# Mish gate on ScalarE and shorter row numbers in the token stage of a decoder layer

## The chip, the cores and the metric

The kernel runs on one core of one Trainium2 chip. The metric is the time of one launch in device microseconds (us), lower is better. In the profile PE is TensorE's matmul stream, PEld its weight loads, DVE is VectorE, ACT is ScalarE, POOL is GpSimd and SP is SyncE.

## What is computed

One decoder layer over 64 sequences of 64 tokens with 256 features: 4096 tokens, or 32 tiles of 128. Three blocks, each behind a layer norm and with a residual:

```python
# 1: retention, 4 heads; the part around the gate
ret = (ret - mean) / jnp.sqrt(var + EPS)          # per sequence and head
ret = ret * gn_weight[None, :, None, None] + gn_bias[None, :, None, None]
g = x @ wg.T
mish = g * jnp.tanh(jax.nn.softplus(g))
return mish * y @ wo.T
# 2: attention over the 16 heads of one token
score = jnp.einsum('bshd,bsgd->bshg', Q, K)
weight = jax.nn.softmax(score, axis=-1)
attn = jnp.einsum('bshg,bsgd->bshd', weight, V).reshape(bs, sl, nf)
# 3: 16 experts, the 4 best of each token, and a shared one
probs = jax.nn.softmax(logits.astype(jnp.float32), axis=-1)
top_w, top_i = jax.lax.top_k(probs, K)
act = jax.nn.silu(g) * u
routed = jnp.einsum('te,tei,eih->th', routing_weight, act, wd)
shared = jax.nn.silu(x @ sg) * (x @ su) @ sd
```

The gate's tanh(softplus(g)) is a rational function of e = exp(g). Before, it is n/(n + 2) with n = e(e + 2). After, it is 1 - 2/(1 + (1 + e)^2), the same value. Both limit g to 18 ahead of the exponential.

## The kernel before, in words

The work has two stages. The **token stage** takes the 32 tiles through five pipeline stages. One step of every engine's program works on five tiles: T[0] is in the retention's projections, T[1] in the retention, T[2] in the attention's queries and scores, T[3] in its softmax and product with the values, T[4] in the routing and the shared expert. There are 36 steps (32 tiles and 4 to drain); in 29 of them both T[1] and T[4] hold a tile. Each engine's `step` function is a list written by hand, and that list is the order in which the engine runs; an engine that waits holds everything behind it. The **expert stage** then takes 144 tiles of gathered rows through the experts; the change doesn't touch it.

The steps that the prediction follows, from the routing of tile T[4]:

- PE computes `logits` into `bank[3]`. DVE takes the maximum (`route_max`, tile `neg_max`), ACT the exponential (`route_exp`), and DVE goes through `top_rec`, `top_prob` (tile `row`), `top_max`, `top_index`, `top_pick` (tile `pick`) and `top_chosen` (tile `chosen`): the four experts of each token as zeros and ones.
- PE's `ranks` counts, for each token and expert, the tokens ahead of it in this tile, and the tile's total. DVE adds the running row number `row_base` (`rows_place`, `rows_pick`), picks the four (`pick_row`), sums them (`rows_sum`) and writes them as integers (`rows_out`, tile `row_u`). GpSimd's `scatter` then sends the rows out.
- PE's `ret_scores` for T[1] needs the same `bank[3]` and so waits for `rows_out`.

Between these DVE does the work of other tiles: `gate_n` of T[1] (tile `n_g`) right behind `route_max`, and `a_sum` of T[3] (tile `attn`). POOL computes the products of T[3] in four calls of `values` (tile `av`): the first as soon as ACT's `soft_exp` (tile `prob`) is there, the second and third behind a small step of the layer norm of T[2] (`ln_scale`), which itself waits for DVE's `ln_eps` (tile `var_eps`), a place ahead of `top_pick`.

The gate of T[1] takes turns between the engines: `gate_min` (DVE, from PSUM), `gate_exp` (ACT), `gate_n` (DVE, n = e(e + 2)), a logarithm and an exponential for the reciprocal (`gate_rec`, ACT), `tanh_part` (POOL, n times reciprocal), `gate_mish` (DVE, times g).

Of the kernel before, what the change touches and what calls it, by code (L numbers as in the profile page):

```python
# [28 lines left out]
EPS = 1e-5  # L29

# [24 lines left out]
def constants():  # L55
# [29 lines left out]
    small[:, 40] = 1.0  # L85
    small[:, 57] = TOKENS + np.arange(P)
# [6 lines left out]
def build(nc, io, out, rows_dram):  # L93
    with ExitStack() as ctx:
# [29 lines left out]
        one = small[0:E, 40:41]  # L124
# [41 lines left out]
        moments = sb("moments", [P, 8])  # L166
# [5 lines left out]
        gm = sb("gm", [P, D])  # L172
# [4 lines left out]
        th_g = sb("th_g", [P, D])  # L177
# [24 lines left out]
        row_of = sb("row_of", [P, E])  # L202
        pick_row = sb("pick_row", [P, TOPK, E])
        row_f = sb("row_f", [P, TOPK])
# [22 lines left out]
        def carve(t, widths):  # L227
# [14 lines left out]
        two = sb("two", [P, 1])  # L242
# [9 lines left out]
            gvar_out gaff_out y_out gm_out eg_out ng_out rec_out th_out mish_out my_out wo_ps x1_out  # L252
            q_ps kv_ps kv_out prod_out score_out sub_out prob_out psum_out prec_out
            av_out attn_out attnn_out aT_ps aT_sb xo_ps x2_out
            logit_ps expl_out lmax_out chosen_out rank_ps rows_out
# [148 lines left out]
        def _(pl):  # L404
# [33 lines left out]
            def tanh_part(T):  # L438
                pl.wait_ge(S["rec_out"], T.t + 1)
                past(pl, S["mish_out"], T.t)  # L440
                nc.gpsimd.tensor_tensor(th_g[:, :], n_g[:, :], rec_g[:, :], ALU.mult).then_inc(S["th_out"], 1)

# [25 lines left out]
            def step(n, c):  # L468
# [8 lines left out]
                at(T[1], tanh_part)  # L477
# [50 lines left out]
        def _(act):  # L528
# [34 lines left out]

            def gate_exp(T):
                act.wait_ge(S["gm_out"], T.t + 1)
                past(act, S["ng_out"], T.t)
                nc.scalar.activation(e_g[:, :], gm[:, :], ACT.Exp).then_inc(S["eg_out"], 1)  # L567

            def gate_rec(T):

                act.wait_ge(S["ng_out"], T.t + 1)
                nc.scalar.activation(ln_g[:, :], n_g[:, :], ACT.Ln, bias=two[:, 0:1]).then_inc(S["achain"], 1)
                act.wait_ge(S["achain"], T.t + 1)
                past(act, S["th_out"], T.t)
                nc.scalar.activation(rec_g[:, :], ln_g[:, :], ACT.Exp, scale=-1.0).then_inc(S["rec_out"], 1)
# [69 lines left out]
            def step(n, c):  # L645
                T = stage_tiles(n, c)
                at(T[4], copy_t, xT3[:, :, :], S["xT3_ps"], S["xT3_sb"])
                at(T[3], soft_exp)
                at(T[1], gate_exp)
                at(T[2], residual1)  # L650
                at(T[4], route_exp)
                at(T[4], shared_silu)
# [64 lines left out]
        def _(pe):  # L717
# [77 lines left out]
            def ranks(T):  # L795

                pe.wait_ge(S["chosen_out"], T.t + 1)
                mm(bank[3][:, 0:E], before[:, :], chosen[:, :], start=True, stop=True)
# [176 lines left out]
        def _(dve):  # L975
# [23 lines left out]
            link(v.memset(two[:, :], 2.0))  # L999
# [93 lines left out]
            def gate_min(T):  # L1093
                dve.wait_ge(S["g_ps"], T.t + 1)
# [261 lines left out]
```

## Time and profile before

| what | value |
|---|---|
| median of 3 runs | 1661.16 us (1658.45 to 1666.89) |
| profiled execution, first to last instruction (its own time is not shown apart from this span) | 1653.5 us |
| busy PE / DVE / POOL / ACT over the span | 75% / 62% / 58% / 38% |
| token stage, about 37 to 1116 us, granted clock 0.81 | PE busy 808 us, DVE 911, POOL 685, ACT 483 |
| expert stage, about 1116 to 1653 us, granted clock 0.93 | PE busy 421 us, DVE 103, POOL 273, ACT 143 |

The busy shares are means over two stages with different limits. The granted clock is TensorE's, 1 for its full 2.4 GHz. A matmul instruction in float32 shows as two records in the trace.

### The profile page before, as it was taken

To read this page: it belongs to the slowest core of one execution; us is meant where nothing else is said; L and a number is where in the kernel's file an instruction comes from. 1 tells how busy PE (TensorE), PEld (TensorE's weight loads), DVE (VectorE), ACT (ScalarE), POOL (GpSimd) and SP (SyncE) were. 2 spreads that over 40 slices of the span, in tenths; PEclk is the share of its full clock that TensorE was granted. 3 is DMA by queue.
4 is the path that set the end of the run, shared out by engine and by line. 5 is a ranking of instruction groups with operands and counts; after the bars stand their busy time and mean duration, and the time that the engine had idled before them with its cause. 6 is when DMAs were issued, how large, how long until landed. Compare 5 with 4: busy or idle time off the path is not lost.

```text
span 1653.5 us, 27548 instructions
## 1 busy us (share of the span) xinstructions
PE 1240.2 (75%) x5538; PEld 851.1 (51%) x5539; DVE 1026.8 (62%) x1956; ACT 635.1 (38%) x2066; POOL 962.0 (58%) x1116
## 2 busy tenths in 40 slices
PE   3677777777877787787778777556888888887883
PEld 3455555555555565455556555434555555555551
DVE  3689888889889888989888898741221212222220
ACT  2345444544444454445444544312222222222220
POOL 1456665666666666666666676543555555555553
PEclk9879877978878878879787888758998999999996
DMA  5000111101101101011011012024444444444442
GB/s 178 13 24 30 37 36 40 42 23 49 40 29 36 53 25 40 30 46 42 23 46 43 30 37 63 30 65 90 79 76 79 79 76 78 78 79 75 77 80 29
DMA packets 73687, 88.00 MB, mean 53 GB/s; under 512 B 10195, under 2 KB 64691, under 8 KB 73654
## 3 DMA queue, kind: packets, MB, share of 16 engines
q0 software_dynamic: 27168, 37.05, 13.2%
q1 hardware_dynamic: 45334, 49.45, 10.6%
q10 hardware_dynamic: 1152, 1.12, 0.2%
q8 instruction: 14, 0.23, 0.1%
q14 instruction: 19, 0.16, 0.0%
HBM read 41.75 MB, written 45.83 MB: 53 GB/s over the span
## 4 chain that ended last, share of the span: by engine, by line
PE 35%; issue 17%; DVE 17%; DMA 14%; POOLq 8%; ACT 5%; POOL 3%; SPq 1%; DVEq 0%; ACTq 0%
DMA out_x<-av,token 13%; POOLq L497 5%; PE bank L768 4%; PE bank L742 4%; DVE pick_row L1175 3%; PE bank L804 3%; PE bank L791 3%; ACT ret_terms L592 3%; PE bank L734 3%; PE bank L831 3%; DVE row_u L1185 3%; PE bank L805 3%; DVE attn L1074 2%; PE bank L837 2%; POOLq L487 2%
## 5 line engine op out<-in xcount | busy, mean ns | idle before, releaser
L435 POOL TENSOR_TENSOR av<-prob,kv 128x1024 f32<-128x1024 f32 x128 | 360.3, 2827 | 97.8 <-DVE attn L1074 57.1
L500 POOL DMA_INDIRECT out_x<-av,token x144 | 225.1, 1563 | 250.2 <-issue 128.0
L1289 DVE COPY av<-bank 88x256 f32<-88x256 f32 x144 | 60.6, 421 | 350.0 <-PE bank L933 350.0
L925 PE MATMUL bank<-w_gu,prod 128*128 x576 | 214.1, 496 | 47.7 <-ACT prod L683 37.2
L695 ACT ACTIVATE av<-bank,weight 128x256 f32<-128x256 f32 x144 | 68.2, 473 | 360.5 <-DMA out_x<-av,token 357.4
L925 PEld LDWEIGHTS bank<-w_gu,prod 128*128 128x128 f32 x576 | 107.0, 198 | 116.4 <-issue 84.2
L465 POOL DMA_INDIRECT expert_rows<-row,row_u x128 | 129.0, 1008 | 52.1 <-issue 44.3
L415 POOL TENSOR_TENSOR rstd<-var_eps,small 128x1 f32<-128x1 f32 x96 | 52.3, 544 | 180.1 <-DVE var_eps L1032 180.1
L1074 DVE TENSOR_REDUCE attn<-av 128x64 f32<-128x1024 f32 x128 | 154.4, 1207 | 3.8 <-POOL av L435 3.8
L1041 DVE TENSOR_TENSOR prod<-bank,kv 128x1024 f32<-128x1024 f32 x128 | 154.6, 1208 | 3.0 <-ACT kv L537 2.6
L940 PE MATMUL bank<-w_d,av 88*128 x576 | 153.6, 390 | 3.6 <-ACT av L695 3.6
L1047 DVE TENSOR_REDUCE scores<-prod 128x64 f32<-128x1024 f32 x128 | 155.1, 1212 | 0.1
L490 POOL CAST token<-prod 128x1 uint32<-128x1 f32 x144 | 105.8, 734 | 9.7 <-DMA prod<-expert_rows 9.7
L940 PEld LDWEIGHTS bank<-w_d,av 88*128 88x128 f32 x576 | 101.4, 196 | 13.1 <-issue 4.0
L491 POOL COPY weight<-prod 128x1 f32 x144 | 104.7, 727 | 0.0
L626 ACT ACTIVATE x<-bank 128x256 f32<-128x256 f32 x32 | 12.3, 383 | 234.6 <-PE bank L742 234.6
L804 PE MATMUL bank<-q_rot,qk_rot 128*128 128x512 f32 x64 | 61.6, 1063 | 54.1 <-DVE row_u L1185 51.8
L915 PE MATMUL bank<-ident,prod 128*128 128x128 f32 x288 | 61.0, 295 | 53.4 <-issue 33.0
L915 PEld LDWEIGHTS bank<-ident,prod 128*128 128x128 f32 x288 | 32.5, 147 | 124.9 <-issue 122.7
L1284 DVE TENSOR_TENSOR av<-bank,prod 128x176 f32<-128x176 f32 x144 | 48.1, 334 | 65.3 <-ACT prod L688 63.8
L768 PEld LDWEIGHTS bank<-xT,w_qk 128*128 128x128 f32 x512 | 81.9, 241 | 7.7 <-issue 1.9
L1102 DVE SCALAR_TENSOR_TENSOR n_g<-e_g 128x256 f32<-128x256 f32 x32 | 79.8, 2493 | 2.3 <-ACT e_g L567 1.8
(166 smaller groups left out, 2754.3 us busy)
## 6 DMA issues: line engine op xcount, KB each, us to landing
prod<-expert_rows SPq DMA_DIRECT2D x144, 136.5 KB, 2.1
w_gu<-in_w_gu SPq DMA_DIRECT2D x16, 352.0 KB
xin<-in_x SPq DMA_DIRECT2D x32, 128.0 KB, 2.0
ctx_t<-in_ctx_t SPq DMA_DIRECT2D x32, 128.0 KB, 2.1
out_x<-x SPq DMA_DIRECT2D x32, 128.0 KB, 1.7
expert_rows<-padding SPq DMA_DIRECT2D x24, 136.5 KB, 4.0
w_d<-in_w_d SPq DMA_DIRECT2D x16, 176.0 KB
out_x<-av,token POOLq DMA_INDIRECT x144
```

The lines of the kernel that those rows point to most:

```text
L435: nc.gpsimd.tensor_tensor(o, pr.unsqueeze(2).to_broadcast([P, QH, XD, XH]), vv.unsqueeze(1).to_broadcast([P, QH, XD, XH]), ALU.mult).then_ ...
L465: pl.indirect_dma_start(rows_dram, bass.IndirectOffsetOnAxis(ap=row_u[T.p][:, k:k + 1], axis=0), row3[T.p][:, :], None).then_inc(scat_done ...
L490: nc.gpsimd.tensor_copy(token[b][:, :], xe[b][:, D + E:RW])
L491: nc.gpsimd.tensor_copy(weight[b][:, :], xe[b][:, bass.ds(e + D, 1)]).then_inc(S["meta_out"], 1)
L500: pl.indirect_dma_start(out, bass.IndirectOffsetOnAxis(ap=token[b][:, :], axis=0), ye[b % 2], None, compute_op=ALU.add).then_inc(add_done[ ...
L768: last = mm(bank[1][:, f * P:(f + 1) * P], w_qk[:, k, f, :], xT1[:, k, :], start=(k == 0), stop=(k == KC - 1))
L804: mm(bank[3][:, :], qk_rot[:, 1, :], q_rot[:, :, :].rearrange("p h t -> p (h t)"), start=True, stop=False)
L925: last = mm(bank[2 + p][:, 0:2 * INNER], xeT[p][:, k, :], w_gu[:, bass.ds(e, 1), k, :].rearrange("p e n -> p (e n)"), start=(k == 0), stop ...
L940: last = mm(bank[6 + p][:, 0:D], aeT[p][:, k, :], w_d[:, bass.ds(e, 1), k, :].rearrange("p e n -> p (e n)"), start=(k == 0), stop=(k == 1))
L1041: v.tensor_tensor(prod[:, q % 2, :].rearrange("p (h g d) -> p h g d", h=QH, g=XH), qq.unsqueeze(2).to_broadcast([P, QH, XH, XD]), kk.unsqu ...
L1047: v.tensor_reduce(scores[:, q * QH * XH:(q + 1) * QH * XH], prod[:, q % 2, :].rearrange("p (a d) -> p a d", d=XD), AX_X, ALU.add).then_inc ...
L1074: v.tensor_reduce(attn[:, q * QH * XD:(q + 1) * QH * XD], av[:, q % 2, :].rearrange("p (a g) -> p a g", g=XH), AX_X, ALU.add).then_inc(S[" ...
```

## The change

The gate stays on ACT for five operations in a row: a relu of 18 - g, an exponential of 18 minus that, a square of e + 1, a logarithm of that plus 1, and the exponential of its negative, 1/(1 + (1 + e)^2). DVE then makes (reciprocal - 1/2) times g in one operation, and the factor -2 that is left over goes into the group norm's weight and bias, once, ahead of the loop. `gate_min` and `gate_n` on DVE and `tanh_part` on POOL are gone. In `ranks` a third matmul adds `row_base` through the identity, so that `rows_place` goes; `pick_row` reads PSUM, and the sum over the four writes integers itself, so that the separate conversion goes. The group norm's variance is made from PSUM and not from a copy; the copy keeps 4 of its 8 columns.

```diff
-            def tanh_part(T):
-                pl.wait_ge(S["rec_out"], T.t + 1)
-                past(pl, S["mish_out"], T.t)
-                nc.gpsimd.tensor_tensor(th_g[:, :], n_g[:, :], rec_g[:, :], ALU.mult).then_inc(S["th_out"], 1)
...
-                at(T[1], tanh_part)
...
+            def gate_relu(T):
+                act.wait_ge(S["g_ps"], T.t + 1)
+                nc.scalar.activation(r_g[:, :], bank[4][:, 0:D], ACT.Relu, bias=gate_max, scale=-1.0).then_inc(S["relu_out"], 1)
+
             def gate_exp(T):
-                act.wait_ge(S["gm_out"], T.t + 1)
-                past(act, S["ng_out"], T.t)
-                nc.scalar.activation(e_g[:, :], gm[:, :], ACT.Exp).then_inc(S["eg_out"], 1)
+                act.wait_ge(S["relu_out"], T.t + 1)
+                nc.scalar.activation(e_g[:, :], r_g[:, :], ACT.Exp, bias=gate_max, scale=-1.0).then_inc(S["eg_out"], 1)
+
+            def gate_square(T):
+                act.wait_ge(S["eg_out"], T.t + 1)
+                nc.scalar.activation(n_g[:, :], e_g[:, :], ACT.Square, bias=gate_one).then_inc(S["sq_out"], 1)
+
+            def gate_ln(T):
+                act.wait_ge(S["sq_out"], T.t + 1)
+                nc.scalar.activation(ln_g[:, :], n_g[:, :], ACT.Ln, bias=gate_one).then_inc(S["achain"], 1)
 
             def gate_rec(T):
 
-                act.wait_ge(S["ng_out"], T.t + 1)
-                nc.scalar.activation(ln_g[:, :], n_g[:, :], ACT.Ln, bias=two[:, 0:1]).then_inc(S["achain"], 1)
                 act.wait_ge(S["achain"], T.t + 1)
-                past(act, S["th_out"], T.t)
+                past(act, S["mish_out"], T.t)
                 nc.scalar.activation(rec_g[:, :], ln_g[:, :], ACT.Exp, scale=-1.0).then_inc(S["rec_out"], 1)
...
                 at(T[4], copy_t, xT3[:, :, :], S["xT3_ps"], S["xT3_sb"])
+                at(T[1], gate_relu)
                 at(T[3], soft_exp)
                 at(T[1], gate_exp)
                 at(T[2], residual1)
+                at(T[1], gate_square)
                 at(T[4], route_exp)
+                at(T[1], gate_ln)
                 at(T[4], shared_silu)
...
             def ranks(T):
 
                 pe.wait_ge(S["chosen_out"], T.t + 1)
-                mm(bank[3][:, 0:E], before[:, :], chosen[:, :], start=True, stop=True)
+                past(pe, S["base_out"], T.t)
+                mm(bank[3][:, 0:E], before[:, :], chosen[:, :], start=True, stop=False)
+                mm(bank[3][:, 0:E], ident[:, :], row_base[:, :], start=False, stop=True)
                 mm(bank[3][:, E:2 * E], ones[:, :], chosen[:, :], start=True, stop=True).then_inc(S["rank_ps"], 1)
...
-            link(v.memset(two[:, :], 2.0))
+            link(v.tensor_scalar(gn_w[:, :], gn_w[:, :], -2.0, None, ALU.mult))
+            link(v.tensor_scalar(gn_b[:, :], gn_b[:, :], -2.0, None, ALU.mult))
...
-            def gate_min(T):
-                dve.wait_ge(S["g_ps"], T.t + 1)
-                past(dve, S["eg_out"], T.t)
-                v.tensor_scalar(gm[:, :], bank[4][:, 0:D], 18.0, None, ALU.min).then_inc(S["gm_out"], 1)
-
-            def gate_n(T):
-
-                dve.wait_ge(S["eg_out"], T.t + 1)
-                past(dve, S["th_out"], T.t)
-                v.scalar_tensor_tensor(out=n_g[:, :], in0=e_g[:, :], scalar=2.0, in1=e_g[:, :], op0=ALU.add,
-                                       op1=ALU.mult).then_inc(S["ng_out"], 1)
-
             def gate_mish(T):
-                dve.wait_ge(S["th_out"], T.t + 1)
+
+                dve.wait_ge(S["rec_out"], T.t + 1)
                 past(dve, S["my_out"], T.t)
-                v.tensor_tensor(mish[:, :], bank[4][:, 0:D], th_g[:, :], ALU.mult).then_inc(S["mish_out"], 1)
+                v.scalar_tensor_tensor(out=mish[:, :], in0=rec_g[:, :], scalar=-0.5, in1=bank[4][:, 0:D], op0=ALU.add,
+                                       op1=ALU.mult).then_inc(S["mish_out"], 1)
...
-                v.tensor_copy(moments[:, :], bank[3][:, 0:8]).then_inc(c, 1)
+                v.tensor_copy(moments[:, :], bank[3][:, 0:4]).then_inc(c, 1)
...
-                v.scalar_tensor_tensor(out=neg_msq[:, :], in0=moments[:, 0:4], scalar=-1.0, in1=moments[:, 0:4],
+                v.scalar_tensor_tensor(out=neg_msq[:, :], in0=bank[3][:, 0:4], scalar=-1.0, in1=moments[:, 0:4],
...
-                v.scalar_tensor_tensor(out=gvar[:, :], in0=moments[:, 4:8], scalar=EPS, in1=neg_msq[:, :],
+                v.scalar_tensor_tensor(out=gvar[:, :], in0=bank[3][:, 4:8], scalar=EPS, in1=neg_msq[:, :],
...
-            def rows_place(T):
+            def rows_pick(T):
+
                 dve.wait_ge(S["rank_ps"], T.t + 1)
-                v.tensor_tensor(row_of[:, :], bank[3][:, 0:E], row_base[:, :], ALU.add).then_inc(rows, 1)
-
-            def rows_pick(T):
-                dve.wait_ge(rows, 4 * T.t + 1)
-                v.tensor_tensor(row_base[:, :], bank[3][:, E:2 * E], row_base[:, :], ALU.add).then_inc(rows, 1)
-                v.tensor_tensor(pick_row[:, :, :], pick[:, :, :], row_of[:, :].unsqueeze(1).to_broadcast([P, TOPK, E]),
+                v.tensor_tensor(pick_row[:, :, :], pick[:, :, :], bank[3][:, 0:E].unsqueeze(1).to_broadcast([P, TOPK, E]),
                                 ALU.mult).then_inc(rows, 1)
-
-            def rows_sum(T):
-                dve.wait_ge(rows, 4 * T.t + 3)
-                v.tensor_reduce(row_f[:, :], pick_row[:, :, :], AX_X, ALU.add).then_inc(rows, 1)
+                v.tensor_tensor(row_base[:, :], bank[3][:, E:2 * E], row_base[:, :], ALU.add).then_inc(S["base_out"], 1)
 
             def rows_out(T):
                 past(dve, scat_done[T.p], 16 * TOPK * T.half)
-                dve.wait_ge(rows, 4 * T.t + 4)
-                v.tensor_copy(row_u[T.p][:, :], row_f[:, :]).then_inc(S["rows_out"], 1)
+                dve.wait_ge(rows, T.t + 1)
+                dve.wait_ge(S["base_out"], T.t + 1)
+                with nc.allow_low_precision(reason="row numbers, whole and small"):
+                    v.tensor_reduce(row_u[T.p][:, :], pick_row[:, :, :], AX_X, ALU.add).then_inc(S["rows_out"], 1)
...
                 at(T[4], route_max)
-                at(T[1], gate_n)
                 at(T[2], ln2_stats)
...
                 at(T[4], top_chosen)
                 at(T[3], a_sum, 0)
-                at(T[4], rows_place)
                 at(T[4], rows_pick)
-                at(T[4], rows_sum)
                 at(T[0], ln1_stats)
                 at(T[0], ln_mean, 0)
                 at(T[4], rows_out)
...
                 at(T[2], soft_sub)
-                at(T[0], gate_min)
```

On DVE in the first step with all of them (the routing of tile 0), before, from the maximum to the first of T[3]'s sums; `stats`, `mv` and `var_eps` belong to the layer norm of T[2], `n_g` to the gate of T[1]:

```order
L1134 TENSOR_REDUCE neg_max<-bank 128x1
L1102 SCALAR_TENSOR_TENSOR n_g<-e_g 128x256
L1011 BN_STATS stats<-x 128x6
L1141 RECIPROCAL rec_l<-sum_l 128x1
L1028 BN_AGGR mv<-stats 128x2
L1145 TENSOR_SCALAR row<-exp_l,rec_l 128x16
L1146 COPY row<-token_no 128x1
```

And after the change, at the same place:

```order
L1131 TENSOR_REDUCE neg_max<-bank 128x1
L1018 BN_STATS stats<-x 128x6
L1138 RECIPROCAL rec_l<-sum_l 128x1
L1035 BN_AGGR mv<-stats 128x2
L1142 TENSOR_SCALAR row<-exp_l,rec_l 128x16
L1143 COPY row<-token_no 128x1
```

`n_g` is gone from between the maximum and the statistics; `row` is what `top_prob` writes. Further down the same step of DVE, before, from `chosen` to the row numbers:

```order
L1164 TENSOR_REDUCE chosen<-pick 128x16
L1074 TENSOR_REDUCE attn<-av 128x64
L1170 TENSOR_TENSOR row_of<-bank,row_base 128x16
L1174 TENSOR_TENSOR row_base<-bank,row_base 128x16
L1175 TENSOR_TENSOR pick_row<-pick,row_of 128x64
L1180 TENSOR_REDUCE row_f<-pick_row 128x4
L1011 BN_STATS stats<-xin 128x6
L1028 BN_AGGR mv<-stats 128x2
L1185 CAST row_u<-row_f 128x4
```

And after:

```order
L1161 TENSOR_REDUCE chosen<-pick 128x16
L1081 TENSOR_REDUCE attn<-av 128x64
L1168 TENSOR_TENSOR pick_row<-pick,bank 128x64
L1170 TENSOR_TENSOR row_base<-bank,row_base 128x16
L1018 BN_STATS stats<-xin 128x6
L1035 BN_AGGR mv<-stats 128x2
L1177 TENSOR_REDUCE row_u<-pick_row 128x4
```

`row_of` and the cast are gone, `pick_row` takes its second operand from PSUM, and the sum moves to where the cast stood. On ACT in the same step, before (`xT` is the copy of T[4]'s turned input, `x` the residual of T[2], `sh_s` the shared expert's silu):

```order
L532 ACTIVATE xT<-bank 128x256
L631 ACTIVATE prob<-score_sub 128x256
L567 ACTIVATE e_g<-gm 128x256
L616 ACTIVATE x<-bank 128x256
L541 ACTIVATE exp_l,sum_l<-bank,neg_max 128x16
L580 ACT_TABLE_LOAD
L580 ACTIVATE sh_s<-bank 128x256
```

And after:

```order
L524 ACTIVATE xT<-bank 128x256
L558 ACTIVATE r_g<-bank,small 128x256
L632 ACTIVATE prob<-score_sub 128x256
L562 ACTIVATE e_g<-r_g,small 128x256
L617 ACTIVATE x<-bank 128x256
L566 ACTIVATE n_g<-e_g,small 128x256
L533 ACTIVATE exp_l,sum_l<-bank,neg_max 128x16
L570 ACTIVATE ln_g<-n_g,small 128x256
L581 ACT_TABLE_LOAD
L581 ACTIVATE sh_s<-bank 128x256
```

The relu stands ahead of `prob`, the square ahead of the routing's exponential, and the logarithm, which stood later in the step, ahead of the table load of silu. No table load is added.

## Rows read from the trace of the kernel before

**Rows 1.** Busy time by stretch: the token stage and the expert stage.

```profile
core 0: us, PE busy (x) PEld busy (x) DVE busy (x) ACT busy (x) POOL busy (x), PEclk, DMA share, GB/s
37.00:1116.00 1079.00, 808.23 (x3756) 572.73 (x3756) 911.07 (x1640) 482.96 (x1599) 684.71 (x669) 0.81 0.12 37
1116.00:1653.00 537.00, 421.04 (x1728) 269.97 (x1728) 102.92 (x288) 143.29 (x433) 272.93 (x433) 0.93 0.47 75
```

**Rows 2.** Who waited for whom: us in total, times, longest us.

```profile
PE bank L798 <- DVE chosen L1164: 53.2, 30, 2.6
PE bank L804 <- DVE row_u L1185: 51.8, 29, 2.3
```

**Rows 3.** Busy time of four steps in a row, columns as in rows 1.

```profile
423.38:455.00 31.62, 23.69 (x120) 16.55 (x120) 28.43 (x51) 15.08 (x51) 21.30 (x22) 0.89 0.14 47
455.00:488.71 33.71, 27.12 (x121) 18.85 (x121) 28.68 (x52) 15.44 (x52) 21.72 (x22) 0.75 0.08 28
...
sum 129.66, PE 99.84 PEld 71.69 DVE 114.72 ACT 61.21 POOL 85.73; mean PE 24.96 PEld 17.92 DVE 28.68 ACT 15.30 POOL 21.43
```

**Rows 4.** The chain of waits inside one step: start, us on the chain, what.

```profile
553.24 2.44 issue
...
559.35 2.14 DVE pick_row L1175
...
562.51 1.67 DVE row_u L1185
```

**Rows 5.** The same step in order of time, all engines: start, us.

```profile
552.03 0.42 ACT L631 ACTIVATE prob<-score_sub 128x256 f32<-128x256 f32 x1
...
552.34 0.42 ACT L567 ACTIVATE e_g<-gm 128x256 f32<-128x256 f32 x1
...
552.64 2.83 POOL L435 TENSOR_TENSOR av<-prob,kv 128x1024 f32<-128x1024 f32 x1 [1.20 <-ACT prob L631]
...
552.97 0.17 DVE L1134 TENSOR_REDUCE neg_max<-bank 128x1 f32<-128x16 f32 x1 [0.92 <-PE bank L760]
553.16 2.59 DVE L1102 SCALAR_TENSOR_TENSOR n_g<-e_g 128x256 f32<-128x256 f32 x1
...
556.36 0.24 DVE L1145 TENSOR_SCALAR row<-exp_l,rec_l 128x16 f32<-128x16 f32 x1
...
557.38 0.13 DVE L1032 TENSOR_SCALAR var_eps<-mv 128x1 f32<-128x1 f32 x1
...
557.80 0.21 DVE L1164 TENSOR_REDUCE chosen<-pick 128x16 bf16<-128x64 f32 x1
...
558.16 0.17 PE L798 MATMUL bank<-chosen,before 128*128 128x16 bf16 x1 [1.77 <-DVE chosen L1164]
...
558.56 5.58 POOL L435 TENSOR_TENSOR av<-prob,kv 128x1024 f32<-128x1024 f32 x2
...
564.22 1.22 PE L804 MATMUL bank<-q_rot,qk_rot 128*128 128x512 f32 x1 [2.26 <-DVE row_u L1185]
```

**Rows 6.** The last steps of the token stage, where T[1] has no tile and no `n_g` stands.

```profile
1049.73 2.35 DVE L1185 CAST row_u<-row_f 128x4 uint32<-128x4 f32 x1
...
1070.65 5.55 POOL L435 TENSOR_TENSOR av<-prob,kv 128x1024 f32<-128x1024 f32 x2 [2.30 <-ACT prob L631]
...
1072.26 1.21 DVE L1145 TENSOR_SCALAR row<-exp_l,rec_l 128x16 f32<-128x16 f32 x1
...
1074.38 1.91 DVE L1158 TENSOR_TENSOR pick<-small,idx 128x64 f32<-128x64 f32 x1
...
1077.91 2.81 DVE L1175 TENSOR_TENSOR pick_row<-pick,row_of 128x64 f32<-128x64 f32 x1
```

**Rows 7.** Groups of instructions by line and shape: busy us, mean ns, idle before.

```profile
L1074 DVE TENSOR_REDUCE attn<-av 128x64 f32<-128x1024 f32 x128 | 154.4, 1207 | 3.8 <-POOL av L435 3.8
L1041 DVE TENSOR_TENSOR prod<-bank,kv 128x1024 f32<-128x1024 f32 x128 | 154.6, 1208 | 3.0 <-ACT kv L537 2.6 <-PE bank L738 0.4
...
L826 PE MATMUL bank<-sums,head_mean 128*128 128x8 f32 x64 | 14.2, 294 | 65.8 <-ACT ret_terms L592 65.8
```

More of the change, by code:

```diff
@@ L29 @@
 EPS = 1e-5
+GATE_MAX = 18.0
 XB = 4
@@ L85, in constants @@
     small[:, 40] = 1.0
+    small[:, 41] = GATE_MAX
     small[:, 57] = TOKENS + np.arange(P)
@@ L123, in build @@
         expert_no, region0, minus_half, eye3 = small[:, 0:16], small[:, 16:32], small[:, 32:36], small[0:3, 36:39]
-        one = small[0:E, 40:41]
+        one, gate_one, gate_max = small[0:E, 40:41], small[:, 40:41], small[:, 41:42]
         gn_w = sb("gn_w", [P, 4])
@@ L165, in build @@
         sums = sb("sums", [P, 8])
-        moments = sb("moments", [P, 8])
+        moments = sb("moments", [P, 4])
         neg_msq = sb("neg_msq", [P, 4])
@@ L171, in build @@
         gshift = sb("gshift", [P, 4])
-        gm = sb("gm", [P, D])
+        r_g = sb("r_g", [P, D])
         e_g = sb("e_g", [P, D])
@@ L176, in build @@
         rec_g = sb("rec_g", [P, D])
-        th_g = sb("th_g", [P, D])
         mish = sb("mish", [P, D])
@@ L201, in build @@
         row_base = sb("row_base", [P, E])
-        row_of = sb("row_of", [P, E])
         pick_row = sb("pick_row", [P, TOPK, E])
-        row_f = sb("row_f", [P, TOPK])
         row_u = pair("row_u", [P, TOPK], U32)
@@ L241, in build @@
         token = [sb(f"token{b}", [P, 1], U32) for b in range(XB)]
-        two = sb("two", [P, 1])
         bank = [ctx.enter_context(nc.psum_tensor(f"bank{b}", [P, 512], F32)) for b in range(8)]
@@ L251, in build @@
             qk_ps pv_ps g_ps rot_parts rot_out qrot_out pass_out v_out sc_ps att_out ret_ps sums_out stat_ps
-            gvar_out gaff_out y_out gm_out eg_out ng_out rec_out th_out mish_out my_out wo_ps x1_out
+            gvar_out gaff_out y_out relu_out eg_out sq_out rec_out mish_out my_out wo_ps x1_out
             q_ps kv_ps kv_out prod_out score_out sub_out prob_out psum_out prec_out
             av_out attn_out attnn_out aT_ps aT_sb xo_ps x2_out
-            logit_ps expl_out lmax_out chosen_out rank_ps rows_out
+            logit_ps expl_out lmax_out chosen_out rank_ps base_out rows_out
             sg_ps su_ps shs_out sha_out shd_ps xall_out chain pchain achain ln_chain0 ln_chain1 ln_chain2
```

## The prediction

> **What bounds the kernel now.** I read the busy time by stretch first. The token stage takes 1079 us of the span, and no engine fills it: DVE is busy 911 us, PE 808 us at a granted clock of 0.81, POOL 685, ACT 483 [rows 1]. The change touches this stage alone; the expert stage (537 us) keeps its time. So the token stage is a chain of waits, and one step of it is worth looking at closely. Four steps in a row take 129.66 us, 32.4 us each [rows 3], and the pattern repeats after four.
>
> The list of waits says what PE, the busiest engine that is not held by itself, waits for inside a step: 53.2 us in 30 waits for `chosen` and 51.8 us in 29 waits for `row_u` [rows 2], 1.77 and 1.79 us each. Both are DVE's. The chain of waits shows what DVE does in that time: 2.44 us of "issue" inside `n_g`, 2.14 us in `pick_row`, 1.67 us in `row_u` [rows 4].
>
> These three do little work. `n_g` handles 256 elements in 2.59 us, while `chosen`, a reduction over as many inputs as `pick_row` has, takes 0.21 us [rows 5]. The step in order of time shows why. `n_g` runs from 553.16 to 555.75, and POOL's first product ends at 552.64 + 2.83 = 555.47. POOL's next two run from 558.56 to 564.14 without a gap, so the first of them ends at about 561.4: `pick_row`, from 559.35, ends at 561.5. The second ends at 564.14, and `row_u`, from 562.51, ends at 564.2 [rows 4, 5]. Each of the three ends when a product of POOL ends. They are being held, and not by data. Other DVE work isn't: the reductions of `av` and the products with an operand in PSUM (`prod`) take 1207 and 1208 ns on average over 128 of each, many of them beside a product of POOL [rows 7]. What the three have in common is that all they read and write is in SBUF, either with two inputs or as a copy. That also tells what the new forms cost: `pick_row` with one operand in PSUM, a reduction that writes integers, and `mish` with g in PSUM are of the kinds that aren't held.
>
> **The change part by part**, in the step of [rows 5], and then for a step in general. The times below 560 us are where a thing would fall if the step began at the same place.
>
> `n_g` goes, and DVE comes to `top_prob` (`row`) earlier. It needs the exponential of the routing, which ACT now issues behind a relu and a square. ACT's starts lie 0.31 us apart (552.03, 552.34), so that is about 0.6 us, and `top_prob` could start near 554.3. But this is a tensor-scalar operation from SBUF to SBUF over 16 elements, and in the trace it has always come after POOL's first product, behind `n_g` (0.24 us). Only one row shows it beside a product: in the next to last step, where T[1] has no tile, it takes 1.21 us, from 1072.26 to 1073.47, and POOL's first of two products ends there (1070.65 + 5.55/2 = 1073.43) [rows 6]. So I expect the hold to move from `n_g` to `top_prob`. The product itself starts 0.31 us later, since the relu stands ahead of `prob`: it ends at 555.78, and `top_prob` just behind it at 555.81, against 556.60 before. `chosen` follows 1.41 us behind as before. **First term: -0.79 us** at `ranks`.
>
> The Trainium skill, "SBUF — State Buffer", section "SBUF: two separate sides", states the rule behind this: a port pair is shared by VectorE and GpSimd as an exclusive lock, taken by a VectorE operation in a two-port mode or with two SBUF inputs, and whoever comes first keeps it for the whole instruction. By that rule removing `n_g` alone would give back only what `top_prob` doesn't wait for, as the row at 1072.26 has it; a reader who left the lock out would count the whole 1.77 us of the wait.
>
> The next candidate for the hold is `pick`, with two SBUF inputs; in the same last step it took 1.91 us beside the second product [rows 6]. In a full step POOL stands still before that, since its second product comes behind a layer norm step that waits for `var_eps`. `var_eps` starts at 557.38 and the second product at 558.56, 1.18 us later; `pick` stands right behind `var_eps` on DVE and `chosen`, two places on, ends at 558.01 [rows 5]. That order and that distance stay. I count nothing.
>
> The third matmul in `ranks`: float32, 16 columns. The nearest rows are the float32 matmul of 8 columns, two records of 294 ns each [rows 7], and the bf16 one of 0.17 us [rows 5]. Between 0.17 and 0.59 us; I take, as the **second term, +0.30 us** of PE's time. DVE doesn't see it, because a sum over `av` of 1.2 us stands between `chosen` and `pick_row`.
>
> `row_u`: from the end of `chosen` (558.01) to the end of `row_u` (564.18) it is 6.17 us. `pick_row` gives back about 1.9 (2.14 to the 0.21 of `chosen`), the cast 1.67, `row_of` about 0.2. That leaves 2.4 us behind a `chosen` that ends at 557.22, so `row_u` is there at about 559.6. PE before was done with what stands ahead of `ret_scores` at 564.22 - 2.26 = 561.96; now at 561.96 - 0.79 + 0.30 = 561.5. So it no longer waits for `row_u`, with 1.9 us to spare; even if the new reduction were held to the end of the second product (561.4 - 0.8), that would be in time. **Third term: -1.79 us**, the mean of the wait.
>
> Is anything else late then? ACT's copies of the rotated queries run beside PE's query matmuls and end with them. DVE's work between `row_u` and the end of the retention starts 4 us or so earlier, PE's 2.3 us, so DVE is no later for PE than before. POOL's products start with the same `var_eps` and move by the same 0.8 us. The other gate operations lie in slack: `gate_min` (DVE waits 0.92 us for PE just behind it [rows 5]), the product on POOL, the logarithm, which moves to an earlier place on ACT. The variance from PSUM shortens a DVE operation that PE doesn't wait for. Each would cost what it saves now, some tenths, if that cover were gone; I count 0.
>
> **PE's own speed.** PE's busy time in a step isn't fixed: 23.69 us in the step with a granted clock of 0.89, 27.12 us in that with 0.75, 24.96 us on average, for the same 120 matmuls [rows 3]. After the 2.26 us of waiting for `row_u`, the one shown matmul of `ret_scores` takes 1.22 us [rows 5]. With 2.3 us less waiting in each step I expect steps like the best: bounds 0 and 23.69 - 24.96 = -1.27, and since one wait of about 1 us for `chosen` and those later in the step stay, I take **-0.90 us**.
>
> **Sum:** -0.79 + 0.30 - 1.79 - 0.90 = -3.18 us a step. In 29 steps both T[1] and T[4] hold a tile: -92 us. In the last three steps `row_u` (2.35 us) and `pick_row` (2.81) are held too [rows 6], partly beside other waits: -3 us, between 0 and -5. Two scalings of four numbers ahead of the loop fall into the loading of the weights. The span goes from 1653.5 to 1558.5 us. The median of the runs is 7.7 us above the span, so 1661.2 - 95 = 1566 us.
>
> **The rivals.**
> - *`top_prob` isn't held* beside a product in the full steps. Then `chosen` comes ahead of PE, the whole 1.77 us go: -1.77 + 0.30 - 1.79 - 0.90 = -4.16, 29 times and 3: 1537 us. Against it stands the 1.21 us [rows 6]; for it, that it's one row.
> - *Less comes of it:* PE's clock stays as it is, the third matmul costs 0.59 us and a third of the `row_u` wait turns into waits for ACT's copies, on which more has been put: -0.79 + 0.59 - 1.2 = -1.4 a step, 1620 us. ACT's 15 us of 32 busy [rows 3] speak against it.
> - *Slower: `pick` is held by POOL's second product.* Were it held to the end in every step (2.8 us), `chosen` would come at 559.9, PE would wait 3.6 us there in place of 1.77, which eats all that `row_u` gives, and the clock would stay at the 0.75 of the worst step: +2.16 of PE's time, about +2.0 a step, 1720 us. It decides from the point at which `pick` starts later than 1.18 us after `var_eps`; it stands directly behind it.
> - *No change:* the products of POOL move so that the hold falls on another operation with the same sum. I see none that is long enough.
>
> **How the numbers follow.** The forecast 0.56 (1540 to 1592 us with its own bounds), `top_prob` free 0.12, less 0.24, slower 0.03, no change 0.05. The range of 1530 to 1622 us leaves out the last two and the edges of the others. Runs of this kernel differ by about 0.5%, so that is what a measurement can tell: faster by over 0.5% 0.92, within 0.05, slower 0.03.
>
> **What would show it.** In the profile of the changed kernel: `row` (`top_prob`) takes about 1.2 to 1.5 us and ends with POOL's first product, `pick_row` and the new `row_u` take 0.2 to 0.25 us, PE's wait for `chosen` falls to about 1 us, that for `row_u` is gone from the list, steps take about 29.2 us, and the granted clock of the token stage is above 0.81. It is wrong if `row` takes 0.24 us, if `mish`, `pick_row` or `row_u` are held by POOL, or if PE waits for something new ahead of `ret_scores`.

## The result, and the profile after

The changed kernel takes 1506.36 us (median of 4 runs, 1503.21 to 1508.55), the kernel before in the same runs 1661.76 us: a ratio of 0.906, 95% interval 0.904 to 0.908, 155 us less. The forecast was 1566 us, in a range of 1530 to 1622: the direction holds, but the gain is 155 us where 95 were forecast, and the time lies below the range.

The gain is in the token stage. The busy time by stretch, columns as in [rows 1], with the token stage of the changed kernel and the expert stage behind it:

```profile
37.00:962.00 925.00, 733.12 (x3824) 536.52 (x3824) 731.89 (x1516) 509.39 (x1679) 659.13 (x635) 0.89 0.13 42
962.00:1506.00 544.00, 422.15 (x1728) 270.85 (x1728) 102.48 (x290) 143.56 (x433) 274.72 (x435) 0.92 0.47 77
```

The token stage is 154 us shorter, 925 us for 1079, and its granted clock is 0.89 for 0.81 [rows 1]. PE's busy time fell by 75 us, although the program has 64 more records of matmuls. In the list of waits the wait for `row_u` [rows 2] is gone. The wait ahead of `ranks` is left in each of the 29 full steps, at 1.0 to 1.2 us where it was 1.6 to 1.8: 18 cases in all are put down to `chosen` (one of them, of 2.7 us, stands behind the full steps) and 12 to "issue". The largest sum inside a step is that for ACT's sums, which the kernel before had as well:

```profile
PE bank L832 <- ACT ret_terms L593: 65.6, 32, 2.1
...
PE bank L803 <- DVE chosen L1161: 21.4, 18, 2.7
...
PE bank L803 <- issue: 12.2, 12, 1.0
```

Two steps in order of time, each from one routing's maximum to the next, against those of [rows 3]:

```profile
346.24:373.54 27.30, 22.22 (x122) 16.26 (x122) 22.68 (x47) 16.11 (x54) 20.65 (x21) 0.94 0.10 35
...
483.32:511.88 28.56, 23.46 (x122) 17.67 (x122) 22.87 (x47) 16.10 (x54) 20.65 (x20) 0.88 0.16 52
```

Over twelve steps in a row the granted clock is 0.94 in eight and 0.88 in four, so the lower of now is about the best of before (0.89).

The hold did what the forecast said. The routing in order of time, against [rows 5]: start, us, engine, line, operation.

```profile
373.54 2.84 POOL L433 TENSOR_TENSOR av<-prob,kv 128x1024 f32<-128x1024 f32 x1 [1.53 <-ACT prob L632]
373.54 0.17 DVE L1131 TENSOR_REDUCE neg_max<-bank 128x1 f32<-128x16 f32 x1 [1.26 <-PE bank L764]
...
374.95 1.46 DVE L1142 TENSOR_SCALAR row<-exp_l,rec_l 128x16 f32<-128x16 f32 x1
...
377.62 0.22 DVE L1161 TENSOR_REDUCE chosen<-pick 128x16 bf16<-128x64 f32 x1
...
378.08 0.18 PE L803 MATMUL bank<-chosen,before 128*128 128x16 bf16 x1 [1.11 <-DVE chosen L1161]
...
378.11 0.37 PE L804 MATMUL bank<-row_base,ident 128*128 128x16 f32 x2
...
378.36 1.57 PE L818 MATMUL bank<-xT,w_su 128*128 128x128 f32 x12
378.38 5.65 POOL L433 TENSOR_TENSOR av<-prob,kv 128x1024 f32<-128x1024 f32 x2
...
378.88 0.21 DVE L1168 TENSOR_TENSOR pick_row<-pick,bank 128x64 f32<-128x64 f32 x1
...
379.87 0.22 DVE L1177 TENSOR_REDUCE row_u<-pick_row 128x4 uint32<-128x64 f32 x1
...
381.97 0.70 PE L810 MATMUL bank<-q_rot,qk_rot 128*128 128x512 f32 x1
```

`row` (`top_prob`) takes 1.46 us and ends at 376.41, just behind POOL's first product (376.38). `pick_row` and `row_u` take 0.2 us with POOL's products running beside them. `row_u` is there at 380.1, and PE comes to the retention's scores only at 381.97.

### The profile page after: what moved, and what is told of

Its sections match the earlier page's. It is cut to its first block, busy times and chain, and to the rows that moved or that the text cites. A ratio compares the mean times of both kernels' runs of the same rounds, so it can differ in the third digit from the quotient of the medians.

```text
span 1506.8 us, 27478 instructions
## 1 busy us (share of the span) xinstructions
PE 1166.7 (77%) x5602; PEld 815.6 (54%) x5603; DVE 846.1 (56%) x1829; ACT 660.1 (44%) x2130; POOL 937.8 (62%) x1084
## 4 chain that ended last, share of the span: by engine, by line
issue 21%; PE 19%; DVE 15%; DMA 15%; ACT 10%; POOL 10%; POOLq 8%; ACTq 1%; SPq 0%; DVEq 0%
DMA out_x<-av,token 15%; DVE attn L1081 5%; POOLq L489 5%; POOL av L433 5%; PE bank L795 4%; PE bank L746 3%; PE bank L738 3%; POOLq L479 2%; POOL rstd L413 2%; PE bank L772 2%; DVE scores L1054 2%; ACT q_pass L546 1%; DVE prod L1048 1%; PE bank L818 1%; DVE att_t L1109 1%
## 5 line engine op out<-in xcount | busy, mean ns | idle before, releaser
L921 PEld LDWEIGHTS bank<-ident,prod 128*128 128x128 f32 x288 | 32.8, 147 | 126.0 <-issue 124.7
L772 PE MATMUL bank<-xT,w_qk 128*128 128x128 f32 x512 | 79.4, 321 | 1.6 <-ACT xT L524 1.6
L1018 DVE BATCH_NORM_STATS2 stats<-x 128x6 f32<-128x256 f32 x64 | 27.4, 428 | 76.8 <-ACT x L622 58.3
L687 ACT ACTIVATE prod<-bank 128x256 f32<-128x256 f32 x144 | 55.2, 383 | 22.9 <-PE bank L921 21.8
```

The source lines that it names most:

```text
L772: last = mm(bank[1][:, f * P:(f + 1) * P], w_qk[:, k, f, :], xT1[:, k, :], start=(k == 0), stop=(k == KC - 1))
L921: last = nc.tensor.transpose(bank[p][:, k * P:(k + 1) * P], xe[b][:, k * P:(k + 1) * P], ident[:, :])
```

## The experiments

To see where in the step the time went, I cut each step at three points: PE's first matmul of `ranks`, its first matmul of the retention's scores, DVE's `attn_n`. Here is one step of the kernel before, in these four parts; columns as in [rows 1]:

```profile
488.63:493.79 5.16, 3.43 (x18) 1.92 (x18) 4.92 (x16) 3.51 (x7) 3.01 (x2) 1.00 0.17 51
493.79:499.85 6.06, 3.24 (x21) 2.44 (x21) 5.82 (x9) 2.69 (x7) 5.80 (x3) 0.95 0.00 0
499.85:508.09 8.24, 6.05 (x22) 3.47 (x22) 8.05 (x12) 2.72 (x18) 5.54 (x5) 0.83 0.15 29
508.09:521.24 13.15, 12.04 (x60) 10.32 (x61) 9.95 (x18) 6.45 (x20) 7.01 (x13) 0.74 0.20 75
```

And one of the changed kernel:

```profile
373.54:378.08 4.54, 3.43 (x18) 1.90 (x18) 3.82 (x15) 4.49 (x10) 3.38 (x2) 1.00 0.19 58
378.08:381.97 3.89, 3.34 (x23) 2.60 (x24) 3.11 (x9) 2.47 (x8) 3.81 (x3) 1.00 0.00 0
381.97:389.03 7.06, 4.73 (x23) 2.94 (x22) 7.00 (x10) 3.09 (x19) 6.34 (x5) 1.00 0.20 52
389.03:400.93 11.90, 10.70 (x60) 8.69 (x61) 8.96 (x17) 5.89 (x19) 7.15 (x12) 0.86 0.19 72
```

In the third part the same matmuls take PE 6.05 us before and 4.73 now; that they run at the higher of PE's two levels (2.4 GHz) throughout shows in the granted clock of 1.00. The table has the means over 16 steps in a row of each kernel, worked out from such rows: us of each part, and the granted clock in brackets.

| kernel | time, us | step | to `ranks` | to the scores | to `attn_n` | to the next maximum |
|---|---|---|---|---|---|---|
| before | 1661.8 | 32.46 | 5.17 (1.00) | 6.07 (0.83) | 8.75 (0.79) | 12.48 (0.78) |
| changed | 1506.4 | 27.55 | 4.49 (1.00) | 3.89 (1.00) | 7.06 (0.99) | 12.11 (0.83) |
| e1, gate alone | 1611.6 | 31.29 | 4.46 (1.00) | 6.07 (0.98) | 8.61 (0.79) | 12.15 (0.81) |
| e2, row numbers alone | 1580.3 | 30.17 | 5.19 (1.00) | 4.99 (0.77) | 7.07 (0.99) | 12.92 (0.74) |
| e7, variance alone | 1661.2 | 32.61 | 5.17 (1.00) | 6.07 (0.82) | 8.94 (0.77) | 12.43 (0.78) |
| e3, before, idle matmuls | 1636.2 | 31.84 | 5.18 (1.00) | 6.09 (1.00) | 8.03 (0.95) | 12.54 (0.76) |
| e4, changed, nothing held | 1493.3 | 27.31 | 3.42 (1.00) | 4.28 (1.00) | 7.05 (0.99) | 12.55 (0.73) |
| e5, changed, DVE later | 1557.4 | 29.35 | 4.49 (1.00) | 3.89 (1.00) | 8.22 (0.95) | 12.75 (0.74) |
| e6, changed, PE waits | 1602.8 | 30.72 | 4.49 (1.00) | 5.73 (0.98) | 8.43 (0.81) | 12.07 (0.86) |
| e9, changed, idle matmuls | 1472.6 | 26.74 | 4.49 (1.00) | 3.89 (1.00) | 7.06 (1.00) | 11.30 (0.93) |
| e8, e4 and idle matmuls | 1442.4 | 25.80 | 3.42 (1.00) | 4.29 (1.00) | 7.06 (1.00) | 11.04 (0.93) |
| e10, e8 and more of them | 1430.0 | 25.18 | 3.42 (1.00) | 4.29 (1.00) | 7.06 (1.00) | 10.41 (1.00) |

Of the 4.91 us that a step gained (4.99 over all 29 full steps), the first part has 0.68 (forecast 0.79), the second 2.18 (forecast 1.79 less 0.30), the third 1.69 and the fourth 0.37. In the fourth PE stands idle 1.2 us both before and now, and 0.7 to 1.3 us in all the kernels of the table: its length follows PE's busy time. What the forecast missed is in the second and the third. My **clock theory** was that PE, no longer standing still twice for 1.8 us, keeps its higher level; the **DVE theory** that DVE's work behind `row_u`, 4.6 us earlier, had been on the path.

**The parts alone (e1, e2, e7).** e1 keeps only the gate's part of the diff and e2 only the part of the row numbers; their core:

```diff
# e1
-                at(T[1], gate_n)
+                at(T[1], gate_relu)
+                at(T[1], gate_square)
+                at(T[1], gate_ln)
# e2
+                mm(bank[3][:, 0:E], ident[:, :], row_base[:, :], start=False, stop=True)
-                v.tensor_copy(row_u[T.p][:, :], row_f[:, :]).then_inc(S["rows_out"], 1)
+                    v.tensor_reduce(row_u[T.p][:, :], pick_row[:, :, :], AX_X, ALU.add).then_inc(S["rows_out"], 1)
# e7
-                v.scalar_tensor_tensor(out=gvar[:, :], in0=moments[:, 4:8], scalar=EPS, in1=neg_msq[:, :],
+                v.scalar_tensor_tensor(out=gvar[:, :], in0=bank[3][:, 4:8], scalar=EPS, in1=neg_msq[:, :],
```

For e1 I expected:

> The kernel before with the gate's part of the change alone (relu, exponential, square, logarithm and exponential on ACT, one product on DVE); row numbers and variance as before. Clock theory (the 1.6 us a step that came beyond the forecast is PE at its higher level, since two of its waits went): pick_row and row_u are still held by POOL, all of it 0.7 us earlier, so PE still waits 1.8 us for row_u and 1 us for chosen; clock 0.82 to 0.86, -0.7 to -1.2 us a step in 29 steps, 1626 to 1641 us. DVE theory (it is DVE's work behind row_u that was on the path and came 4.6 us earlier): it comes only 0.7 us earlier here, 1641 us. If something else of the gate (its hops between engines) was on the path: below 1615 us.

For e2:

> The kernel before with the row numbers' part alone (base added in the rank matmul, pick_row from PSUM, integers from the reduction); gate and variance as before. n_g is held as before, so PE's wait for chosen stays at 1.8 us; that for row_u goes. Clock theory: -1.5 us for the wait net of the third matmul, and PE's busy time between the 24.96 us of before and the 22.5 us of after, so -2.3 to -3.5 us a step, 1560 to 1594 us, clock 0.85 to 0.89. DVE theory: the work behind row_u comes 3.9 us earlier, -1.5 and -1.0 a step, about 1589 us, at any clock. If the two parts together give much less than the whole (155 us), they help each other: the clock theory says so, the DVE theory doesn't.

For e7:

> The kernel before with the variance's part alone (from PSUM, copy of 4 columns). gvar isn't held by POOL's tanh product any more, 0.5 us of DVE's time a step. The forecast gave it nothing, since DVE then waits for PE's logits: 1655 to 1667 us, within 0.4% of before. If DVE's time there is on the path: -0.5 us a step, 1646 us.

e1 gave 1611.64 us, 0.972 (0.968 to 0.976): a larger gain than either theory had. The third part is nearly as long as before (8.61 us), and PE's wait for `row_u` is longer, 2.27 us on average where it was 1.79:

```profile
PE bank L810 <- DVE row_u L1182: 65.9, 29, 2.3
```

PE's work between `ranks` and the scores takes 3.25 us on average for 3.87, and this wait takes in what that saves: the second part is 6.07 us as before. Of the 1.17 us a step, 0.71 is the earlier `chosen`; 0.33 lies in the last part, at a granted clock of 0.81 for 0.78, which I hadn't forecast. The time also lies below the 1615 us under which I had named the gate's hops between engines. The trace doesn't bear them out: in the last part PE's idle time is 1.2 us as before, and its busy time 10.96 us for 11.31.

e2 gave 1580.34 us, 0.953 (0.949 to 0.958), inside what the clock theory had and 9 us below the DVE theory's figure: the third part is already that of the changed kernel, while the second, behind the wait for `chosen` that is left at its old length, still has a clock of 0.77 (it takes about 5.5 us in eleven of the sixteen steps and 3.9 us in five). e7 gave 0.9999 (0.999 to 1.001): the variance's part is worth nothing.

The parts sum to 48 + 79 + 1 = 128 us, the whole is 155: they help each other by 27 us. By the table this lies mostly in the second part of the step, which gains 2.18 us in the changed kernel, nothing in e1 and 1.08 us in e2. The gate's part makes PE faster there, but the wait for `row_u` takes that in; the row numbers' part takes this wait away, but PE's work there takes 4.43 us on average, and 3.34 in the changed kernel.

**Idle matmuls into the kernel before (e3).** PE does work that nobody reads in place of waiting; DVE, ACT and POOL are untouched.

```diff
+            def warm(b, n):
+                for _ in range(n):
+                    mm(bank[b][:, 3 * P:4 * P], before[:, :], ones[:, :], start=True, stop=True)
...
+                    bank_free(n, read("pass_out", 0), read("sha_out", 4))
+                    warm(2, 16)
                     bank_free(n, read("expl_out", 4, True), read("gvar_out", 1), read("att_out", 1), read("rows_out", 4))
...
+                    warm(0, 16)
                     bank_free(n, read("rows_out", 4, True), read("expl_out", 4, True), read("gvar_out", 1), read("att_out", 1))
```

> The kernel before, unchanged but for idle matmuls of PE: 16 bf16 ones of 128 columns into a free corner of PSUM ahead of the wait for chosen, and 16 ahead of the wait for row_u. DVE, ACT and POOL have the same work. Clock theory: PE isn't idle in those 1.8 us and keeps its higher level, so the matmuls of the scores behind row_u take 1.13 us in place of 2.08 in all steps; from row_u to the next routing 0.5 to 1.3 us less a step, 1623 to 1646 us, clock above 0.87. DVE theory: 1661 us, or some us more where the idle matmuls run past the wait.

1636.24 us, 0.988 (0.983 to 0.992), a gain of 1.2% and clear of the noise: faster by doing more. The waits are filled in part: 22.5 us for `chosen` and 37.9 us for `row_u` are left of the 53.2 and 51.8 [rows 2]. The third part of a step:

```profile
492.04:500.03 7.99, 4.73 (x22) 2.94 (x22) 7.99 (x11) 2.73 (x18) 5.29 (x5) 1.00 0.26 85
```

PE's matmuls take the 4.73 us of the changed kernel. But the part is still 0.9 us longer, since now DVE is busy through all of its 7.99 us. So the clock is a cause, and not the whole.

**A wait put back into the changed kernel (e6).** DVE as early as in the changed kernel, PE idle ahead of the scores as before.

```diff
                 if T[1]:
                     bank_free(n, read("rows_out", 4, True), read("expl_out", 4, True), read("gvar_out", 1), read("att_out", 1))
+                    if T[2]:
+                        past(pe, S["prod_out"], QCH * T[2].t + 1)
                     ret_scores(T[1])
```

> The changed kernel with a wait of PE put back ahead of the retention's scores: it waits for DVE's first product of queries and keys, which ends about 1.7 us after PE gets there now (8.4 and 10.1 us behind the routing's maximum). So PE stands idle as long there as it did for row_u before, but row_u and all of DVE's work are as early as in the changed kernel. Clock theory: the idle time costs itself and then PE's higher level: +1.7 us and 0.5 to 1.3 us more a step, clock back to 0.82 to 0.87, 1555 to 1595 us. Path theory with the clock of no weight: the scores come 1.7 us later, the decay mask only 0.7 us, so +0.7 to +1.7 us a step, 1527 to 1556 us, clock as in the changed kernel (0.90).

1602.8 us, 0.965 (0.963 to 0.966), so 96 us more than the changed kernel, a little above what even the clock theory had. The wait and the third part:

```profile
PE bank L810 <- DVE prod L1050: 54.9, 30, 2.2
```

```profile
482.57:490.97 8.40, 6.22 (x22) 3.55 (x22) 5.35 (x8) 2.72 (x18) 6.76 (x8) 0.81 0.19 61
```

A wait of 1.83 us costs 3.2 us a step: itself, and 1.4 us in the part behind it, where PE's matmuls are back at 6.22 us. Against the clock theory stands one thing: the mean clock of the whole run is 0.881 and so above the 0.87 that I had named.

With before and changed, e3 and e6 make a table of two by two. The third part takes 8.75 us with DVE late and the clock low, 8.03 us with the clock high, 8.43 us with DVE early, 7.06 us with both (in e6 DVE even has 1.8 us more of a start on PE than in the changed kernel). Either alone gives 0.3 to 0.7 us, the two together 1.7; over all 29 full steps, where the kernel before takes 9.00 us there, it is 0.6 and 1.0 of 1.9. The path there goes through PE and through DVE, and they are nearly level. The 27 us between the parts and the whole don't come from here, as e2 alone has this part at 7.07 us.

**DVE later in the changed kernel (e5).**

```diff
+            def late(T):
+                past(dve, ch["late"], 2 * T.t)
+                v.tensor_reduce(idle_out[:, :], decay_tab[:, :].rearrange("p (a b) -> p a b", b=16), AX_X, ALU.add).then_inc(ch["late"], 1)
+                v.tensor_reduce(idle_out2[:, :], decay_tab[:, :].rearrange("p (a b) -> p a b", b=16), AX_X, ALU.add).then_inc(ch["late"], 1)
...
                 at(T[3], a_sum, 1)
+                at(T[4], late)
```

> The changed kernel with 1.2 us of idle work put into DVE's list (two reductions of 512 elements each, into a tile that nobody reads), behind the sum of POOL's second product, so ahead of the retention's decay mask. Path theory (in the changed kernel this stretch of the step runs from the hold over POOL's second product through DVE's work without a gap to attn_n, so DVE is the path): +1.1 to +1.25 us a step, 1538 to 1543 us. If PE alone were the path there, as the forecast's sum took it, DVE would have up to 4.6 - 2.3 = 2.3 us in hand and this costs nothing: 1501 to 1511 us.

1557.44 us, 0.937 (0.936 to 0.939), 51 us more than the changed kernel and 1.8 us a step, which is more than either theory had: 1.16 in the third part, as the path theory had, and 0.64 more in the fourth, at a clock of 0.74 for 0.83. DVE has no slack in the third part. The chain of waits of the changed kernel, from the routing to `attn_n`, says the same (start, us on the chain):

```profile
402.41 0.07 DVE row L1142
...
402.62 1.16 issue
...
404.86 0.55 POOL rstd L413
...
405.83 2.83 POOL av L433
...
408.69 1.01 DVE attn L1081
...
411.11 1.20 DVE scores L1054
412.31 0.59 DVE att_t L1109
412.90 1.12 DVE attn L1081
...
415.08 1.06 DVE attn L1081
```

The hold in `row` (1.16 us), the layer norm step behind it, POOL's second product, and then DVE's list without a gap.

**Nothing held (e4).** The last hold on that chain is taken away by a place in PSUM for the routing's exponential.

```diff
-                nc.scalar.activation(exp_l[:, :], bank[3][:, 0:E], ACT.Exp, bias=neg_max[:, 0:1],
+                nc.scalar.activation(bank[5][:, D:D + E], bank[3][:, 0:E], ACT.Exp, bias=neg_max[:, 0:1],
...
-                v.tensor_scalar(row3[T.p][:, D:D + E], exp_l[:, :], rec_l[:, 0:1], None, ALU.mult).then_inc(top, 1)
+                v.tensor_scalar(row3[T.p][:, D:D + E], bank[5][:, D:D + E], rec_l[:, 0:1], None, ALU.mult).then_inc(top, 1)
```

> The changed kernel with the routing's exponential written to PSUM, so that the probabilities (row, held 1.2 us by POOL's first product in each step) have an operand in PSUM and aren't held. If the hold is what makes PE wait for chosen (21.4 us in all): row takes 0.2 us, that wait goes from the list, -0.7 us a step, 1480 to 1490 us by the wait alone, down to 1475 us if the clock rises too. If POOL's products (whose second waits for the layer norm) are what bounds the step: no more than 5 us gained. If something else holds chosen at the same time: 1506 us.

1493.34 us, 0.902 (0.898 to 0.906), 13 us less than the changed kernel and 3 us above the range by the wait alone. In order of time:

```profile
423.49 2.85 POOL L432 TENSOR_TENSOR av<-prob,kv 128x1024 f32<-128x1024 f32 x1 [1.62 <-ACT prob L631]
```

```profile
424.90 0.23 DVE L1141 TENSOR_SCALAR row<-bank,rec_l 128x16 f32<-128x16 f32 x1
...
426.04 0.38 DVE L1154 TENSOR_TENSOR pick<-small,idx 128x64 f32<-128x64 f32 x1
```

`row` isn't held beside the product; `pick`, with two inputs in SBUF, now is for a moment: it takes 0.38 us and ends at 426.42, just behind the product (426.34). The wait for `chosen` is gone and the step comes to `attn_n` 0.69 us earlier, which is the 20 us expected. But the last part is 0.44 us longer, at a clock of 0.73, with 11.43 us of PE's work for 10.92. What one end of the step gave, PE's clock at the other end took back in part.

**Idle matmuls in the waits that are left (e8, e9, e10).** PE still waits 2.05 us for ACT's sums and 0.9 us for `attn_n`, right ahead of that last part.

```diff
             def group_moments(T):
+                warm(0, 24)
                 pe.wait_ge(S["sums_out"], T.t + 1)
...
+                    warm(0, 8)
                     turn(T[3], attn_n, S["attnn_out"], S["aT_ps"])
```

> The kernel of e4 (exponential in PSUM, nothing held on the routing's path) with idle matmuls of PE in the two waits that are left: 24 bf16 ones ahead of the wait for ACT's sums of the retention (2.05 us idle), 8 ahead of the turn of attn_n (0.9 us). Clock theory: PE keeps its higher level, clock above 0.93, the 23.1 us of PE's work in a step goes towards 22.0, -0.5 to -1.1 us a step, 1461 to 1479 us. If the clock has no weight, or the idle matmuls run past the waits: 1490 to 1510 us.

> The changed kernel with the idle matmuls of e8 alone (24 ahead of the wait for ACT's sums, 8 ahead of the turn of attn_n); the routing's exponential stays in SBUF, so the probabilities are held as in the changed kernel. Clock theory: the last part of the step, from attn_n to the next routing, where the granted clock is 0.83, goes from 12.1 to about 11.0 us as in e8, the rest stays: -1.1 us a step, 1468 to 1482 us. If e8 owed its gain to the two things together: 1490 to 1506 us.

> The kernel of e8 with more idle matmuls, 30 and 14 in place of 24 and 8, so that the 0.5 and 0.3 us that PE still stands idle there go too. Clock theory: granted clock from 0.98 towards 1 in the token stage, the longer steps (26.5 us) become like the shorter (25.1 us): 1425 to 1440 us. If the idle matmuls run past the waits: +0.1 to +0.4 us a step, 1445 to 1455 us.

e8: 1442.38 us, 0.868 (0.866 to 0.870). e9, the changed kernel with the same and the hold in place: 1472.64 us, 0.887 (0.883 to 0.891). e10: 1429.99 us, 0.863 (0.860 to 0.866). The third and fourth part of a step of e10:

```profile
403.15:410.22 7.07, 6.86 (x62) 5.03 (x62) 6.69 (x10) 3.10 (x19) 6.35 (x5) 1.00 0.19 60
410.22:420.59 10.37, 9.71 (x69) 8.14 (x67) 8.96 (x18) 5.90 (x19) 6.86 (x12) 1.00 0.21 78
```

The 44 idle matmuls fit into the two waits: the third part stays at 7.06 us. The fourth falls to 10.4 us, with the clock at 1.00 in the whole step. e8 gained 51 us on e4 (I had expected 14 to 32), e9 34 us on the changed kernel, as expected. e10 is the fastest of all, 76 us below the changed kernel, 0.863 of the kernel before.

## Why the prediction was wrong

Point by point, in its own steps:

- *What bounds the kernel.* Right: two waits of PE for DVE, and three DVE operations that end with POOL's products.
- *First term, -0.79 us: the hold moves from `n_g` to `top_prob`.* Right in kind and nearly in size: -0.68 us at `ranks`, PE's wait there 1.0 to 1.2 us (forecast about 1), `row` 1.46 us (forecast 1.2 to 1.5). In all 29 full steps `row` takes 1.38 to 1.47 us and ends 0.03 us behind POOL's first product; in e4, with one operand in PSUM, it takes 0.23 us beside that product. This agrees with the shared port's rule in the Trainium skill ("SBUF — State Buffer", "SBUF: two separate sides").
- *Second term, +0.30 us for the third matmul.* A bit too much: from the first matmul of `ranks` to the one behind them it is 0.28 us now (378.08 to 378.36), and was 0.13 us before (558.16 to 558.29), so +0.15.
- *Third term, -1.79 us for `row_u`.* Right: the wait is gone, `row_u` is there 1.9 us ahead of PE as worked out, `pick_row` and the sum that writes integers aren't held. The second part of the step fell by 2.18 us, 0.69 more than the two terms say; 0.53 of that is PE's own busy time there (3.87 to 3.34 us on average), and 0.15 the second term.
- *Fourth term, PE's own speed, -0.90 us within 0 and -1.27.* **This is the step that failed.** I took for a bound the best of the four steps of before as a whole, 23.69 us of PE's work at a clock of 0.89. That step still had both waits in it, and its third part, from the scores to `attn_n`, ran at a clock of 0.80; in the last of the four steps this part ran at 0.98. The two:

```profile
434.53:442.99 8.46, 6.29 (x22) 3.55 (x22) 8.03 (x11) 2.72 (x18) 5.65 (x5) 0.80 0.13 27
532.49:540.48 7.99, 4.73 (x22) 2.94 (x22) 7.99 (x12) 2.72 (x18) 5.30 (x5) 0.98 0.09 34
```

PE's busy time in the best of each part among the same four steps (3.42 from 521.24 to 526.40, 3.24 from 493.79 to 499.85, 4.73 as shown, 10.79 from 442.99 to 455.02) adds up to 22.2 us. That is a bound of -2.8 in place of -1.27, and it stood in the trace of before. With the wait for `row_u` gone and that ahead of `ranks` at 1.1 us, PE's work takes 22.5 us a step on average (270.0 us in twelve steps), 2.5 less than the 24.96 of before, with the third matmul included. e6 measures it from the other side: one wait of 1.83 us put back costs 1.4 us more than itself.

- *The sum of a step.* PE's idle time fell by 2.4 us (forecast 0.79 + 1.79 = 2.58), its busy time by 2.5 us (forecast 0.90 less 0.30 = 0.60). So the 1.7 us a step that the forecast missed lie in PE's busy time.
- *"DVE is no later for PE than before", counted 0.* It belongs to the same failure. As long as PE ran low, DVE was level with it between the scores and `attn_n`; with PE fast, DVE's earlier start is needed. e3 has the clock without that and gets 0.7 us of the 1.7.
- *Gate on ACT, variance, edges.* ACT's added work hurt nothing that the waits show. The variance's part is zero (e7). At the end of the stage the last three intervals between routings fell from 32.8, 28.0 and 26.7 us to 28.8, 25.1 and 25.8; the last two, where no full step stands, gave 3.8 us (forecast 3).
- *From the span to the median, 7.7 us.* In the runs of the record a time lies 1.7 to 1.9 us above its own span. By that the profiled execution of before was some 6 us quicker than its median (an estimate), and that of the changed kernel, at 1508.55 us, was 2 us slower than its own. So some 8 of the 60 us that the forecast missed are scatter between executions; the spans fell by 146.7 us (1653.5 to 1506.8), the medians by 155.4.
- *The rivals.* `top_prob` was held, and e4 shows what its freedom would have been worth, 13 us and not the 28 that I had for it, since the last part of the step runs lower there. `pick` wasn't held in the changed kernel's full steps (0.22 us). "Less comes of it" had the sign of the error wrong: more came.

What stays open: why PE's level in the last part differs so much between kernels that do the same there (0.73 in e4, 0.83 in the changed kernel, 0.86 in e6). That filling the two waits ahead of that part raises it is shown by e8, e9 and e10, which fill both at once; which of the two counts, and which matmuls then run low in a given step, isn't shown. Nor is a wait always followed by the lower level: behind the wait for `row_u` before, the third part ran at 0.98 to 0.99 in three of sixteen steps. The 0.33 us of e1 in its last part belong there too.

## What to carry to other kernels

A wait of TensorE can cost more than its length (1.83 us cost 3.2 us a step here): price it with what the matmuls behind it take at either level. Don't take the best step of a kernel that still waits as the bound of one that doesn't; add up the best of each part of the step instead (22.2 us here, where the best step had 23.69 and 22.5 was measured). Two engines that end a stretch nearly level have to be made earlier together: here a test of one alone showed at most about half. Where a VectorE operation ends with a GpSimd operation that it has no data from, look at where its operands lie: one of them in PSUM (`row`, 1.46 to 0.23 us), or a reduction in place of a copy (`row_u`, 1.67 to 0.22 us), took the hold away here.

## What the runs showed of the hardware that was not expected

Matmuls that nobody reads, put into PE's waits, shorten the kernel: 1.2% on the kernel before (e3), 34 us on the changed one (e9), and 63 us from e4 to e10 with the clock at 1.00 all through the step. The hold by POOL's products meets an operation of 16 elements per partition (1.46 us in place of 0.23), and one operand moved to PSUM was enough to be rid of it (e4).
